# A transformer block on eight cores: row steps in a ring of four, another order of attention and remaps, modulation loaded first

## The edit

The row steps go through four buffers and semaphores instead of two. The slots of a round are put in another order (round 0, which has neither attention nor output products, gets an order of its own without "o" slots), and the steps S and ND sit at other slots. The load of Vg is issued at the head of the next round instead of at the end of its own. VectorE's order within a round is changed: the statistics of chunk c+2 come at the end of round c, the row steps before the last K/Q remaps' operands, masks before quotients. At the start the modulation weights are issued first, x and the constants between them, and GpSimd's weight loads wait for the fourth and sixth modulation product. Behind the last round the four last evictions go ahead of the statistics of the second MLP chunk. Several semaphores are merged.

```diff
-    gring = [at("gring%d" % i, 0, [128, 512], extra=FB + 8192 + 2048 * i) for i in range(2)]
+    gring = [at("gring%d" % i, 0, [128, 512], extra=FB + 8192 + 2048 * i) for i in range(4)]
...
-    SLOTS = ("kq", "v", "kq", "o", "kq", "v", "kq", "o",
+    SLOTS = ("kq", "v", "kq", "kq", "o", "v", "kq", "o",
              "kq", "kq", "v", "o", "kq", "kq", "v", "o")
+    SLOTS0 = ("kq",) * 4 + ("v",) * 4 + ("kq",) * 4
+    SAT = (4, 7, 9, 12)
+    NAT = (7, 9, 12, 14)
...
         def _(s):
-            for j in range(2):
-                s.dma_start(out=xr[j][:], in_=xtile(j)).then_inc(x_in[j], 16)
-            for t, nm in ((cfm, "cfm"), (ident, "ident"), ...
+            s.dma_start(out=cfm[:], in_=dr["cfm"]).then_inc(cfm_in, 16)
             for kc in range(KC):
...
+                if kc == 2:
+                    for j in range(2):
+                        s.dma_start(out=xr[j][:], in_=xtile(j)).then_inc(x_in[j], 16)
+                if kc == 4:
+                    for t, nm in ((ident, "ident"), (mask, "mask"), ...
...
             for c in range(NX + 1):
+                if c == NX:
+                    s.wait_ge(at_SB, 4 * NX)
+                    pj_load(2)
+                if 0 < c < NX:
+                    v_load(c - 1)
...
                 for q in gsteps.get(c, ()):
-                    if q >= 2:
-                        s.wait_ge(gx_step, q - 1)
+                    if q >= 4:
+                        s.wait_ge(gx_step, q - 3)
...
-                if c < NX:
-                    s.wait_ge(v_st, 32 * (c + 1))
-                    for j in range(2):
-                        s.dma_start(out=Vg[:, 16 * j:16 * j + 16, :], in_=scr_v[c % 2][j].rearrange(
-                            "h (t g) e -> (h t) g e", t=8)).then_inc(vg_in, 16)
...
         def _(g):
-            wl = ((Wv, "vT", wv_in), (Wk, "kT", wk_in), (Wq, "qT", wq_in), (Wo, "oT", wo_in))
+            wl = ((Wk, "kT", wk_in), (Wv, "vT", wv_in), (Wq, "qT", wq_in), (Wo, "oT", wo_in))
             for k, (t, nm, sm_) in enumerate(wl):
-                if k >= 2:
+                if k == 0:
+                    g.wait_ge(wm_used, 4)
+                elif k == 1:
+                    g.wait_ge(wm_used, 6)
+                else:
                     g.wait_ge(wl[k - 2][2], 16)
...
                     if c > 0:
                         a0 = 4 * (c - 1)
-                        if sl == 3:
-                            attn_S(a0)
-                        elif sl in (6, 9, 11):
-                            m = (6, 9, 11).index(sl)
-                            attn_ND(a0 + m)
-                            attn_S(a0 + m + 1)
-                        elif sl == 14:
-                            attn_ND(a0 + 3)
+                        if sl in NAT:
+                            attn_ND(a0 + NAT.index(sl))
+                        if sl in SAT:
+                            attn_S(a0 + SAT.index(sl))
...
-                if k in (2, 3):
-                    tr_p(1, k - 2)
+                        if u in (0, 2):
+                            tr_p(1, u // 2)
...
                 elu(c, 5)
-                v_evac(c, 2)
-                if att:
-                    quotient(a0 + 2)
-                    masks(a0 + 3)
+                if c > 0:
+                    v_evac(c, 2)
+                for q in gsteps.get(c, ()):
+                    ga_step(q)
                 if o2:
                     o_evac(c - 2, 2)
+                if att:
+                    masks(a0 + 3)
+                    quotient(a0 + 2)
                 elu(c, 6)
                 elu(c, 7)
-                v_evac(c, 3)
-                for q in gsteps.get(c, ()):
-                    ga_step(q)
+                if c > 0:
+                    v_evac(c, 3)
+                if c + 2 < NX:
+                    ln_stats(2 * (c + 2))
                 if att:
                     quotient(a0 + 3)
                 if o2:
                     o_evac(c - 2, 3)
+                if c + 2 < NX:
+                    ln_stats(2 * (c + 2) + 1)
...
+            for i in range(4):
+                o_evac(NX - 1, i)
             for i in range(2, 4):
                 p_obias(i)
...
             for i in range(2, 4):
                 p_nbias(i)
-            for i in range(4):
-                o_evac(NX - 1, i)
```

More of the change, by code:

```diff
@@ L107, in build_nc @@
     gacc = [at("gacc%d" % i, 0, [128, D], extra=FB + 4096 * i) for i in range(2)]
-    gring = [at("gring%d" % i, 0, [128, 512], extra=FB + 8192 + 2048 * i) for i in range(2)]
-    gsc = [at("gsc%d" % i, 0, [128, 512], extra=FB + 12288 + 2048 * i) for i in range(2)]
+    gring = [at("gring%d" % i, 0, [128, 512], extra=FB + 8192 + 2048 * i) for i in range(4)]
+    gsc = [at("gsc%d" % i, 0, [128, 512], extra=FB + 16384 + 2048 * i) for i in range(2)]
     FCb = [at("FCb%d" % g, 8 * g, [128, KC, 512], BF16) for g in range(4)]
@@ L190, in build_nc @@
     PB = [P[4], P[5], P[6], P[0], P[1], P[2]]
-    consts_in = sem("consts_in"); vbob_in = sem("vbob_in"); init_done = sem("init_done")
+    consts_in = sem("consts_in"); cfm_in = sem("cfm_in"); vbob_in = sem("vbob_in"); init_done = sem("init_done")
     silu_done = sem("silu_done")
@@ L200, in build_nc @@
     x_in = [sem("x_in%d" % j) for j in range(2)]
-    ln_st = sem("ln_st"); ln_ag = sem("ln_ag"); ln_va = sem("ln_va"); ln_rs = sem("ln_rs")
+    ln_st = sem("ln_st"); ln_ag = sem("ln_ag"); va_out = sem("va_out"); ln_rs = sem("ln_rs")
     ln_t = sem("ln_t"); ln_h = sem("ln_h"); ln_nb = sem("ln_nb")
@@ L212, in build_nc @@
     x2_st = [sem("x2_st%d" % i) for i in range(4)]
-    gx_in = [sem("gx_in%d" % i) for i in range(2)]
-    gx_step = sem("gx_step"); gat_in = sem("gat_in")
+    gx_in = [sem("gx_in%d" % i) for i in range(4)]
+    gx_step = sem("gx_step"); rows_in = sem("rows_in")
     fcb_in = [sem("fcb_in%d" % i) for i in range(4)]
@@ L218, in build_nc @@
     x2_in = [sem("x2_in%d" % i) for i in range(4)]
-    pb_in = sem("pb_in")
-    p_ob = sem("p_ob"); p_st = sem("p_st"); p_ag = sem("p_ag"); p_va = sem("p_va"); p_rs = sem("p_rs")
+    p_ob = sem("p_ob"); p_st = sem("p_st"); p_ag = sem("p_ag"); p_rs = sem("p_rs")
     p_nb = sem("p_nb"); xn2_out = sem("xn2_out"); x2pb = sem("x2pb")
@@ L238, in build_nc @@
     out_st = [sem("out_st%d" % i) for i in range(4)]
-    f_st = sem("f_st"); f_ag = sem("f_ag"); f_va = sem("f_va"); f_rs = sem("f_rs")
+    f_st = sem("f_st"); f_ag = sem("f_ag"); f_rs = sem("f_rs")
     f_t = sem("f_t"); f_sc = sem("f_sc"); f_q = sem("f_q"); f_xq = sem("f_xq")
@@ L245, in build_nc @@
     f_o = sem("f_o")
-    NCONST = 10
-    SLOTS = ("kq", "v", "kq", "o", "kq", "v", "kq", "o",
+    NCONST = 9
+    SLOTS = ("kq", "v", "kq", "kq", "o", "v", "kq", "o",
              "kq", "kq", "v", "o", "kq", "kq", "v", "o")
+    SLOTS0 = ("kq",) * 4 + ("v",) * 4 + ("kq",) * 4
+    SAT = (4, 7, 9, 12)
+    NAT = (7, 9, 12, 14)
     CM = NX - 4
@@ L258, in xadd, with slots, slot_number @@
         xuse.append((rel, val))
-    def slot_number(sl):
-        return SLOTS[:sl].count(SLOTS[sl])
+    def slots(c):
+        return SLOTS0 if c == 0 else SLOTS
+    def slot_number(c, sl):
+        return slots(c)[:sl].count(slots(c)[sl])
     for c in range(NX):
-        for sl, kind in enumerate(SLOTS):
-            n = slot_number(sl)
+        for sl, kind in enumerate(slots(c)):
+            n = slot_number(c, sl)
             if kind == "kq":
@@ L398, in _ @@
                             ).then_inc(wm_in[kc % 3], 16)
+                if kc == 2:
+                    for j in range(2):
+                        s.dma_start(out=xr[j][:], in_=xtile(j)).then_inc(x_in[j], 16)
+                if kc == 4:
+                    for t, nm in ((ident, "ident"), (mask, "mask"), (qb, "qb_f"),
+                                  (kb, "kb_f"), (ln1w, "ln1w_f"), (ln1b, "ln1b_f"),
+                                  (ln2w, "ln2w_f"), (ln2b, "ln2b_f"), (fcb, "fcb_f")):
+                        s.dma_start(out=t[:], in_=dr[nm]).then_inc(consts_in, 16)
             s.dma_start(out=vb[:], in_=dr["vb_r"].partition_broadcast(128)).then_inc(vbob_in, 16)
@@ L429, in v_store, with v_load @@
                             ).then_inc(v_st, 16)
+            def v_load(c):
+                s.wait_ge(v_st, 32 * (c + 1))
+                for j in range(2):
+                    s.dma_start(out=Vg[:, 16 * j:16 * j + 16, :], in_=scr_v[c % 2][j].rearrange(
+                        "h (t g) e -> (h t) g e", t=8)).then_inc(vg_in, 16)
             def head_split(dst, st, done):
@@ L458, in _ @@
                 for q in gsteps.get(c, ()):
-                    if q >= 2:
-                        s.wait_ge(gx_step, q - 1)
+                    if q >= 4:
+                        s.wait_ge(gx_step, q - 3)
                     kc, hf = q % 16 // 2, q % 2
                     c0 = (2, 5)[q // 16] * D + 512 * hf
-                    s.dma_start(out=gring[q % 2][:], in_=dr["wmod"][
-                        128 * kc:128 * (kc + 1), c0:c0 + 512]).then_inc(gx_in[q % 2], 16)
```

(123 more changed lines are left out.)

## The program it belongs to

```python
mod = (_silu(c) @ wmod).reshape(B, 6, 1, -1)            # c: (8, 1024)
sa, ca, ga, sb, cb, gb = (mod[:, i] for i in range(6))
ga, gb = (sign(v) * max(abs(v), 0.25) for v in (ga, gb))
h = layernorm(x) * (1 + ca) + sa                        # x: (8, 4096, 1024)
# attention block on h
xn = layernorm(h) * ln1_w + ln1_b
q, k = elu(xn @ Wq.T + qb) + 1, elu(xn @ Wk.T + kb) + 1   # 16 heads of 64
v = xn @ Wv.T + vb
kv = einsum('bhnd,bhne->bnde', k, v)                    # sum over the HEADS of one token
qkv = einsum('bhnd,bnde->bhne', q, kv)
qk = einsum('bhnd,bnd->bhn', q, k.sum(over heads))
h = h + (qkv / qk[..., None]) @ Wo.T + ob
a = h + gelu(layernorm(h) ... @ fc.T + fcb) @ proj.T + pb
x = x + ga * a
# a second layernorm with cb, sb, then a gated MLP with ternary weights and 8-bit activations
x = x + gb * ffn(layernorm(x) * (1 + cb) + sb)
```

## The kernel as it stood

| | us |
|---|---|
| median of 3 runs | 3267.57 |
| lowest run | 3264.76 |
| profiled execution, its own time | 3266.72 |
| span of the profiled execution, slowest core | 3265.2 |
| spans of the eight cores | 3238.0 to 3265.2 |
| TensorE busy (share of the span) | 2945.1 (90%) |
| VectorE busy | 1843.3 (56%) |
| ScalarE busy | 1022.4 (31%) |

### Its profile

The page is one execution under the profiler, slowest core; times in us unless marked ns, Lnnn a source line. Parts: engine busy times, 40 slices in busy tenths (PEclk is TensorE's granted clock), DMA queues, the critical chain, the costliest instruction groups (busy, mean ns, idle before and its releaser), DMA issues.

```text
span 3265.2 us, 50611 instructions; the slowest of 8 cores (3238.0 to 3265.2 us)
## 1 busy us (share of the span) xinstructions
PE 2945.1 (90%) x17106; PEld 1629.3 (50%) x17106; DVE 1843.3 (56%) x3112; ACT 1022.4 (31%) x1885; POOL 160.5 (5%) x292
## 2 busy tenths in 40 slices
PE   3677777788868999988999999999999999999998
PEld 1444444444545676755576744444444444444443
DVE  0556565566644656556666645555555555555553
ACT  0444344444522233332233322222222222222221
POOL 0100000000100000000000000000000000000000
PEclk9888888888988999999999999999999999999999
DMA  9454545464765565665676671222222222222221
GB/s 223 108 118 113 130 113 139 104 142 96 145 190 184 184 203 188 197 186 165 191 217 199 207 225 46 59 55 57 59 59 59 59 59 59 59 59 59 59 52 46
DMA packets 500007, 397.31 MB, mean 122 GB/s; under 512 B 353060, under 2 KB 398244, under 8 KB 498472
## 3 DMA queue, kind: packets, MB, share of 16 engines
q1 hardware_dynamic: 489768, 368.89, 40.9%
q0 software_dynamic: 9984, 25.17, 5.0%
HBM read 280.70 MB, written 83.90 MB: 112 GB/s over the span
## 4 chain that ended last, share of the span: by engine, by line
PE 68%; DMA 9%; DVE 7%; SPq 6%; issue 5%; ACT 2%; POOL 1%; DVEq 0%; ACTq 0%; POOLq 0%
PE P L995 14%; PE P L974 13%; PE P L981 13%; PE P L916 10%; PE P L828 8%; PE P L810 2%; PE P L860 2%; SPq L434 2%; DMA prep<-gT 2%; PE P L871 2%; DMA wm<-wmod 1%; DMA x2r<-scr_x 1%; DMA prep<-dT 1%; DMA scr_x<-hb 1%; SPq L494 1%
## 5 line engine op out<-in xcount | busy, mean ns | idle before, releaser
L974 PE MATMUL P<-Gw,xqT 128*128 128x512 fp8e4 x2048 | 485.5, 380 | 7.1 <-DMA xqT<-xq 5.4
L981 PE MATMUL P<-Uw,xqT 128*128 128x512 fp8e4 x2048 | 484.1, 379 | 0.0
L916 PE MATMUL P<-PJ,hid 128*128 128x512 bf16 x2048 | 462.5, 386 | 20.5 <-ACT hid L1677 20.5
L995 PE MATMUL P<-Dw,pT 128*128 128x512 fp8e4 x2048 | 450.1, 381 | 6.1 <-DMA pT<-pqb 6.1
L1708 ACT ACTIVATE sg<-P,gs 128x512 f32<-128x512 f32 x256 | 176.0, 688 | 826.9 <-PE P L974 744.2
L1496 DVE TENSOR_TENSOR pbuf<-sg,P 128x512 f32<-128x512 f32 x256 | 175.2, 684 | 288.8 <-PE P L981 285.4
L916 PEld LDWEIGHTS P<-PJ,hid 128*128 128x128 bf16 x2048 | 201.1, 99 | 263.6 <-issue 39.0
L1677 ACT ACTIVATE hid<-P,fcb_s 128x256 bf16<-128x256 f32 x512 | 209.9, 476 | 375.4 <-PE P L828 363.5
L995 PEld LDWEIGHTS P<-Dw,pT 128*128 128x128 bf16 x2048 | 201.0, 98 | 250.3 <-issue 10.5
L974 PEld LDWEIGHTS P<-Gw,xqT 128*128 128x128 bf16 x2048 | 200.5, 98 | 250.3 <-issue 10.2
L981 PEld LDWEIGHTS P<-Uw,xqT 128*128 128x128 bf16 x2048 | 200.5, 98 | 242.2 <-issue 1.0
(11 more groups left out here) (121 smaller groups left out, 3039.8 us busy)
## 6 DMA issues: line engine op xcount, KB each, us to landing
prep<-gT SPq DMA_DIRECT2D x128, 256.0 KB, 3.8
prep<-uT SPq DMA_DIRECT2D x128, 256.0 KB, 3.7
prep<-dT SPq DMA_DIRECT2D x128, 256.0 KB, 3.7
xr<-x SPq DMA_DIRECT2D x32, 512.0 KB, 4.8
scr_x<-hb SPq DMA_DIRECT2D x32, 512.0 KB, 4.5
x2r<-scr_x SPq DMA_DIRECT2D x32, 512.0 KB, 6.7
xp<-x SPq DMA_DIRECT2D x32, 512.0 KB, 6.6
scr_x<-xp SPq DMA_DIRECT2D x32, 512.0 KB, 4.5
```

The costliest lines, as they stand in the source:

```text
L916: mm = t.matmul(out=bank[:], lhsT=hid[:, (kc + 16) % 32, 128 * j:128 * (j + 1)], rhs=PJ[:, kc, 512 * n:512 * (n + 1)], start=(kc == first) ...
L974: mm = t.matmul(out=GB[n % 2][:], lhsT=xqT[i % 2][:, kc, :], rhs=Gw[:, kc, 512 * n:512 * (n + 1)], start=(kc == 0), stop=(kc == KC - 1))
L981: mm = t.matmul(out=UB[n % 2][:], lhsT=xqT[i % 2][:, kc, :], rhs=Uw[:, kc, 512 * n:512 * (n + 1)], start=(kc == 0), stop=(kc == KC - 1))
L995: mm = t.matmul(out=bank[:], lhsT=pT[:, kc, :], rhs=Dw[:, kc, 512 * n:512 * (n + 1)], start=(kc == 0), stop=(kc == 31))
```

## Measured

Change in run time: -5.1%.

| | before | after |
|---|---|---|
| median, us | 3266.16 (4 runs) | 3097.73 (4 runs) |
| ratio after to before, 95% interval | | 0.9491 [0.9465, 0.9517] |
| profiled execution, its own time, us | 3266.72 | 3098.15 |
| span of its slowest core (core 1 in both), us | 3265.2 | 3096.6 |

The time came out 168 us lower; the forecast was 150 us lower, 3117 in a range of 3080 to 3160. In some executions of these kernels the cores of a die show a lower granted clock and the time is some per cent longer (3414.38 us in one of the four before); all ratios leave these out, so the ratio and not the median is what to compare.

A forecast was written before the change was run, and what follows sets the result against it. It took waits in the attention stage and its ends, first 1,000 us, as what could shrink, TensorE being 90% busy behind it. Ring 90, slots 20, start 20 and last output products 20 sum to 150 us: 3117 us, range 3080 to 3160.

The forecast's parts named there:

- main term: Rounds 1 to 11: a ring of four frees SyncE's queue early, about 9 us in each of ten rounds, 90 us.
- The order within the round: New slots put one more 3.5 us K/Q product ahead of first scores and output product: 1.5 us in 14 rounds, 20 us.
- old fast rounds: Later rounds without row steps in the kernel before, 44.7 us each; the forecast took some waits to remain there.
- The start: First projection, at 97.85 us before, should start near 75 us with modulation weights first and statistics done beforehand: 20 us.
- The step that failed: At the start, the first product was said to be limited by the K weight, starting near 75 us.
- The end of the attention stage: Last output products' single 23.2 us wait for an eviction behind statistics goes, part returning as another wait: 20 us.
- The wait that I expected in return: At the attention stage's end, part of the 23.2 us was to return as waiting for the second chunk's normalized rows.
- Behind it: After the attention stage TensorE is 90% busy or more and keeps its work, so nothing was expected there.
- The slower side: Value load and last quotient delay remaps, 4 us more in 14 rounds, start's gain lost: 3325 us; over 2% slower, chance 0.02.

## Afterwards

### Why the prediction was right in its main term and wrong in two others

**The main cause.** In the kernel before, SyncE issued three loads of modulation rows a round into two buffers; the third had to wait until VectorE's first row step, at the end of the round, and every remap and store behind it in the same queue waited with it. The queue stood 33 us in round 6 of the kernel before, and TensorE waited for the remaps of Q and of the attention result (29.4 and 24.5 us in eight rounds). That was the forecast's main term, 9 us in each of ten rounds, 90 us. With nothing but a ring of four buffers put into the old kernel it measured 8.6 us a round (53.1 to 44.5) and 87 us of the whole (3262.56 to 3175.64 us). That the cause is the blocked queue, and not a want of buffers as such, is shown by a second kernel: with two buffers kept and only VectorE's row steps moved ahead of the last two K/Q elements, a round also takes 44.5 us and the kernel 3180.24. Nor is it VectorE's own wait for the third load, which is longer in that faster kernel (40.1 us in eight rounds against 20.5). The change has both cures, so they overlap: with the ring of two put back into the changed kernel it loses only some 32 us (ratio 0.9590 against 0.9491), and with the row steps put back as well a round goes from 40.9 to 49.0 us.

The wait sits in the queue of issues and not in the transfer: in the changed kernel with the ring of two and the late row steps put back, the third load left 28 us behind the first, and the K remap, which has nothing to do with it, 31 us behind the first. The Trainium skill, DMA: Bandwidth & Descriptors, section "Anatomy of one DMA — SWDGE (gpsimd) path", says that DMA engines do not wait on semaphores and that any such wait happens on the issuing sequencer before dispatch; the traces agree by these 28 and 31 us.

**The order within the round: 20 us were forecast, and the term was mis-sized.** The forecast took what remains in the old fast rounds, 44.7 us, and gave the new slots 1.5 us in each of 14 rounds. For the slots that was right: with the old slots put back the changed kernel takes about 23 us more (3121.24). But rounds 2 to 11 take 40.9 us, 3.6 us less than the ring of four alone leaves, and the slots have 1.2 of it. The forecast had no term for the rest of the new order, which has the other 2.4 us, some 24 us over ten rounds; that is mainly the order on VectorE and ScalarE, and the value load at the head of the round. One wait that went with it is TensorE's for the transposes of the next chunk to be copied out of PSUM, 1.9 us a round with the ring of four alone and absent with the old slots in the changed kernel; which of the moves does how much was not run apart.

**The start: 20 us were forecast, 9 came on the slowest core.** The step that failed is the one that had the first projection limited by the K weight near 75 us. The modulation did end early (TensorE's last such product starts at 41.4 us, and the K weight had landed by 57.0), but the first projection started at 88.8 us. GpSimd both loads weights and computes the inverse deviations (the factors 1/deviation of the layernorm), in order: its load of the output weight waits for the V weight, which landed at 69.3 us, and the first inverse deviation stood behind it until 71.0 us, though its statistics were ready at 20.6. With these few instructions put ahead of the two loads, the first projection starts at 64.3 to 68.7 us on the eight cores. Some 16 us of this were left at the first attention round; at the end of the kernel the gain is not clear of noise (ratio 0.9474 with an interval of 0.9438 to 0.9510, against 0.9491). It is the mistake of the kernel's own old round again, a load that waits ahead of work that does not need it, and it could have been read from the diff. In the total this miss and the one above partly cancel, 11 us less than forecast against some 24 us that were not forecast; that the sum came out only 18 us off is in part luck.

**The end of the attention stage: 20 us forecast, 20.7 measured.** The single wait of 23.2 us for the last evictions is gone. The wait that I expected in return, for the second MLP chunk's normalized rows, did not come; 6.4 us came back elsewhere, as the last round's Q remap was waited for 9.9 us and not 3.5.

**Behind it no change was forecast**, as TensorE was read to be 90% busy or more there; three slices of the page before show only 8 tenths, but the matmuls stayed the same, and the mean of the eight cores lost 1.0 us in the rest of the first MLP. The slower side, remaps held back by the value load or the last quotient, did not happen: the Q remap now starts 2.7 us behind the round's second transposes, where it started 12.2 us behind them in the kernel before. What did grow is the wait for V's bank, from 8.3 us to 43.6 in twelve rounds; it is nearly all of TensorE's waits that is left (26.4 of 28.8 us in eight rounds).

**Part of each wait was paid twice.** A round's length as the unit of the sum held this without naming it. Of the 104 us saved in eight rounds (435 to 331), some 75 are time in which TensorE was idle, 104 us there before and 29 after; the other 28.9 are the same matmuls at a higher clock, a mean of 0.95 against 0.87. Behind a wait for a remap the eight matmuls of an output product took 3.57 us in the kernel before, in the midst of work 1.89 us, about the ratio of the two clock levels of 1.2 and 2.4 GHz. The Trainium skill, TensorE: Matmul & The Clock Gate, Part 1, says that a hardware monitor gates the clock by how busy the array has been recently; the traces agree, by those 3.57 and 1.89 us.

### What to carry to other kernels

Read a DMA queue as a program: for each issue that waits, ask what stands behind it and when its releaser runs; a load whose buffer is freed at the end of a round makes all that follows late, and either more buffers or an earlier consumer cured it here, each by 8.6 us a round. When two parts of a change cure the same wait, price them together, and take the fastest rounds that the old trace shows as a bound of one cure only, not of the change. An engine that computes a few small scalars should do them ahead of its waiting loads.

### What the runs showed of the hardware

With some 13 us of waits a round (104 us in eight rounds) TensorE had a mean granted clock of 0.87, with 3.6 us a round 0.95; its busy time for the same matmuls was 331.13 and 302.23 us. In one execution two cores with the same work differed in granted clock over rounds 1 to 11, 0.96 and 0.87, and by 22 us in that stretch; on such a kernel the slowest core can hide a gain of 20 us that other cores show.
